# Reordering the software-pipelined loop of a gated cross-attention and MoE-LoRA kernel, and moving two subtractions from GpSimd to VectorE

**Profiler page.** One profiled execution on the slowest core, in us unless ns is written; L12 is line 12 of the kernel. 1 busy time (PEld: TensorE's weight loads), 2 busy tenths in 40 slices (PEclk: granted clock), 3 DMA queues, 4 the chain that ended last, 5 costly groups with the idle time before them and its releaser, 6 DMA issues.

```text
span 1241.2 us, 33237 instructions
## 1 busy us (share of the span) xinstructions
PE 1135.3 (91%) x12560; PEld 829.3 (67%) x12560; DVE 1014.4 (82%) x1986; ACT 815.3 (66%) x1816; POOL 366.9 (30%) x263
## 2 busy tenths in 40 slices
PE   5459899999999999999999999999999999999997
PEld 4346676766676776767676676767667666776764
DVE  5767988889798888979798897979889788878754
ACT  4547586767758576775857677585767758577442
POOL 4340333312333331333333123333313233330300
PEclk9998899999999999999999999999999999999998
DMA  8351140302003030210303020030303104020000
GB/s 243 100 204 40 48 137 19 120 34 102 34 17 135 17 119 34 102 34 23 129 17 119 34 102 34 19 134 17 119 34 102 37 14 135 0 86 20 1 18 18
DMA packets 43686, 85.32 MB, mean 69 GB/s; under 512 B 6176, under 2 KB 14976, under 8 KB 43520
## 3 DMA queue, kind: packets, MB, share of 16 engines
q1 hardware_dynamic: 43648, 84.80, 20.5%
HBM read 76.15 MB, written 8.63 MB: 68 GB/s over the span
## 4 chain that ended last, share of the span: by engine, by line
PE 29%; DVE 28%; ACT 24%; issue 14%; POOL 1%; DMA 1%; DVEq 1%; ACTq 1%; SPq 0%; POOLq 0%
PE hid L912 13%; PE y L912 10%; ACT hid L446 6%; ACT decay L492 4%; DVE hid L620 4%; ACT gv_h L468 4%; DVE hid L618 4%; PE u_lora L912 2%; DVE C_l L646 2%; DVE gv_l L630 2%; PE ring L912 2%; ACT C_h L504 2%; DVE Ct L642 2%; DVE x L688 2%; DVE st L669 2%
## 5 line engine op out<-in xcount | busy, mean ns | idle before, releaser
L912 PE MATMUL hid<-xT_h,w_h 128*128 128x256 f16 x1024 | 281.4, 275 | 3.6 <-ACT hid L446 1.9
L912 PE MATMUL hid<-xT_l,w_h 128*128 128x256 f16 x1024 | 281.1, 275 | 0.0
L912 PE MATMUL hid<-xT_h,w_l 128*128 128x256 f16 x1024 | 281.1, 274 | 0.0
L446 ACT ACTIVATE hid<-hid,b1s 128x256 f32<-128x256 f32 x512 | 205.8, 475 | 61.1 <-DVE gv_l L630 37.1
L912 PE MATMUL y<-w_h,gv_h 128*128 128x512 f16 x512 | 197.2, 385 | 0.0
L912 PE MATMUL y<-w_l,gv_h 128*128 128x512 f16 x512 | 196.8, 384 | 0.0
L466 ACT ACTIVATE gv_h<-hid 128x512 f16<-128x512 f32 x128 | 80.0, 625 | 159.5 <-DVE hid L618 159.5
L912 PE MATMUL u_lora<-a,gv_h 128*128 128x128 f16 x1024 | 152.1, 222 | 19.1 <-ACT gv_h L468 8.9
L646 DVE TENSOR_TENSOR C_l<-Ct,C_h 128x512 f16<-128x512 f32 x128 | 108.9, 893 | 60.5 <-ACT C_h L504 57.1
L912 PE MATMUL y<-w_h,gv_l 128*128 128x512 f16 x512 | 149.2, 380 | 0.0
L492 ACT ACTIVATE decay<-decay,acol 128x128 f32<-128x128 f32 x480 | 144.7, 386 | 5.9 <-DMA decay<-mscr 5.7
(11 more groups left out here) (193 smaller groups left out, 2515.3 us busy)
## 6 DMA issues: line engine op xcount, KB each, us to landing
decay<-mscr SPq DMA_DIRECT2D x60, 512.0 KB, 5.5
xin<-in_x SPq DMA_DIRECT2D x16, 512.0 KB, 3.5
kin<-in_ctx_T SPq DMA_DIRECT2D x16, 512.0 KB, 8.8
vin<-in_ctx_tok SPq DMA_DIRECT2D x16, 512.0 KB, 3.6
xres<-in_x SPq DMA_DIRECT2D x16, 512.0 KB, 8.1
out<-xoo SPq DMA_DIRECT2D x16, 512.0 KB, 2.8
stage<-in_w1t SPq DMA_DIRECT2D x3, 1024.0 KB, 5.0
xoo<-in_w2t SPq DMA_DIRECT2D x2, 1024.0 KB, 10.0
```

Of the source, the lines that this page charges most:

```text
L446: act.activation(hid[:, int(second), i % 2, k * T:(k + 1) * T], H[i % 2][:, k * T:(k + 1) * T], ACT.Gelu_apprx_tanh, bias=b1s[:, 2 * i + k ...
L912: return pe.matmul(out_, l, r, start=start, stop=stop, skip_group_check=True)
```

**Starting point.**

| | before |
|---|---|
| time, median of 3 | 1244.13 us |
| profiled execution | 1242.88 us |
| its span | 1241.2 us |
| TensorE matmuls busy | 1135.3 us (91%) |
| VectorE busy | 1014.4 us (82%) |
| ScalarE busy | 815.3 us (66%) |
| GpSimd busy | 366.9 us (30%) |
| granted TensorE clock, mean | 0.987 |

**Reference program.**

```python
x = x + tanh(g_xattn) * mlstm(layernorm(x), ctx, ctx)      # q = layernorm(x), k = v = ctx
x = x + tanh(g_ffn) * ffn(layernorm(x))

# mlstm, 16 heads of 32:
ig, fg = [q, k, v] @ Wi + bi, [q, k, v] @ Wf + bf
log_D  = cumulated log_sigmoid(fg), causal, + ig
D      = exp(log_D - max_log_D)
C      = (q k^T / sqrt(32)) * D
h      = C / (max(|sum C|, exp(-max_log_D)) + 1e-6) @ v    # then a norm per head, times ln_scale

# ffn, 8 experts of rank 8, top 2:
base1 = x @ W1.T + b1                                      # 512 -> 2048
for k in range(2):
    h   = gelu(base1 + 2 * (u1 of expert k) @ B1)
    y   = h @ W2.T + b2 + 2 * (u2 of expert k) @ B2
    res += w_topk[k] * y
```

**Modification.** On GpSimd the two subtractions that make the low parts of the values (`vaug[1]`) and of the keys (`kT[1]`) are gone; VectorE does them, the values in step 0 and the keys at the end of step 4. On ScalarE the first evacuation of step 4 goes ahead of the step's first GELU, and the table load for the gates goes ahead of the high parts of step 5's hidden values. On VectorE `decayed` is split into `weighted` and `low_parts`, and in step 3 `weighted(m, 2)` goes ahead of `rests`. In step 7 the sums of step 6 are made ahead of x1's normalisation. On TensorE x1's eight transposes leave the end of step 7 and go into step 0 of the next pass, between the high and the low products of step 6 (`second` is split into `second_high` and `second_low`).

```diff
--- before.py
+++ after.py
@@ -379,6 +379,8 @@
 
                     if past(m - 1):
                         pool.wait_ge(av_p.sem, av_p.at(m - 1, 4))
+                        apart(pool, m - 1, passed)
+                        pool.wait_ge(xn_d.sem, xn_d.at(m - 1, 2))
                     apart(pool, m - 1, passed)
                     pool.wait_ge(ld_v.sem, ld_v.at(m, 16))
                     apart(pool, m, passed)
@@ -390,10 +392,6 @@
                     apart(pool, t, passed)
                     pool.tensor_tensor(pe_[:, :], euler[:, :], ex[:, :], ALU.pow).then_inc(ro_e.sem, 1)
                 if ok(m):
-                    pool.wait_ge(cp_v.sem, cp_v.at(m, 1))
-                    apart(pool, m, passed)
-                    pool.tensor_tensor(vaug[1][:, :, :, 0:DH], v4, vaug[0][:, :, :, 0:DH], ALU.subtract)\
-                        .then_inc(cp_v.sem, 1)
                     causal(m, 0)
                 if ok(p):
                     pool.wait_ge(ln1.sem, ln1.at(p, 3))
@@ -415,9 +413,6 @@
                     pool.wait_ge(ld_k.sem, ld_k.at(p, 16))
                     apart(pool, p, passed)
                     pool.tensor_copy(kT[0][:, :, :], kin[:, :, :]).then_inc(cp_k.sem, 1)
-                    pool.wait_ge(cp_k.sem, cp_k.at(p, 1))
-                    apart(pool, p, passed)
-                    pool.tensor_tensor(kT[1][:, :, :], kin[:, :, :], kT[0][:, :, :], ALU.subtract).then_inc(cp_k.sem, 1)
                 if ok(m):
                     for b in range(2):
                         pool.wait_ge(po_d[b].sem, po_d[b].at(m, 6))
@@ -538,10 +533,9 @@
                             act.preload_act_table_set("gelu_apprx_tanh_and_others")
                     if i == 4 and ok(m):
                         c_high(m, 2)
+                        evacuate(m, 0)
                     if i != 1 and ok(t):
                         gelu(t, i, False)
-                    if i == 4 and ok(m):
-                        evacuate(m, 0)
                     if i == 4 and ok(m):
                         c_high(m, 4)
                     if i == 3 and ok(t):
@@ -580,13 +574,14 @@
                         squares(m, 0)
                     if i == 2 and ok(m):
                         decays(m, ((2, range(4, 8)),))
+                    if i == 6 and ok(p):
+                        act.preload_act_table_set("natural_log_exp_and_others")
                     if i >= 1 and ok(t):
                         hi(t, i - 1)
                     if i == 2 and ok(m):
                         decays(m, ((3, range(8)),))
                     if i == 6 and ok(p):
 
-                        act.preload_act_table_set("natural_log_exp_and_others")
                         act.wait_ge(gat_s.sem, gat_s.at(p, 2))
                         act.activation(gt[:, 1, :], gt[:, 0, :], ACT.Exp).then_inc(gat_e.sem, 1)
                         act.wait_ge(gat_e.sem, gat_e.at(p, 1))
@@ -629,7 +624,7 @@
                 dve.wait_ge(hi_a.sem, hi_a.at(n, 2 * i + 2))
                 tt(gv[1][:, i % 2, 0, :], h0, gv[0][:, i % 2, 0, :], ALU.subtract).then_inc(lo_d.sem, 1)
 
-            def decayed(m, r0):
+            def weighted(m, r0):
 
                 for r in (r0, r0 + 1):
                     dve.wait_ge(qk_p.sem, qk_p.at(m, r + 1))
@@ -641,7 +636,11 @@
                     d = decay[:, r // 4].rearrange("p (c q) s -> p q c s", q=4)[:, r % 4]
                     stt(Ct[:, r % 2], R[r % 2][:, :].rearrange("p (c s) -> p c s", c=4), SC, d,
                         ALU.mult, ALU.mult).then_inc(c_d.sem, 1)
+
+            def low_parts(m, r0):
+
                 for r in (r0, r0 + 1):
+                    dve.wait_ge(c_d.sem, c_d.at(m, r + 1))
                     dve.wait_ge(c_hi.sem, c_hi.at(m, r + 1))
                     tt(Cs[1][:, r % 4], Ct[:, r % 2], Cs[0][:, r % 4], ALU.subtract).then_inc(c_lo.sem, 1)
 
@@ -787,10 +786,15 @@
                             stt(xoo[:, b, :], b2g[:, :], c2[:, b:b + 1], x1[:, b, :], ALU.mult, ALU.add)\
                                 .then_inc(xo_d.sem, 1)
                     if i in (3, 4) and ok(m):
-                        decayed(m, 4 * (i - 3))
+                        weighted(m, 4 * (i - 3))
+                        low_parts(m, 4 * (i - 3))
                     if i == 4 and ok(m):
                         center(m, 0)
-                        decayed(m, 6)
+                        weighted(m, 6)
+                        low_parts(m, 6)
+                    if i == 4 and ok(p):
+                        dve.wait_ge(cp_k.sem, cp_k.at(p, 1))
+                        tt(kT[1][:, :, :], kin[:, :, :], kT[0][:, :, :], ALU.subtract).then_inc(cp_k.sem, 1)
                     if i == 6 and ok(m):
                         scaled(m, 0)
                         residual(m, 0)
@@ -815,6 +819,8 @@
                         if past(p - 1):
                             dve.wait_ge(dec_a.sem, dec_a.at(p - 1, 4))
                         tt(acol[:, :], G[:, 320:352], gb[:, 0:HB], ALU.add).then_inc(mx_d.sem, 1)
+                    if i == 7 and ok(t):
+                        sums(t, 6)
                     if i == 7 and ok(m):
                         dve.wait_ge(rs2.sem, rs2.at(m, 2))
                         for b in range(2):
@@ -840,9 +846,13 @@
                             apart(dve, p - 1, passed)
                             dve.bn_aggr(bn[:, 0, 0, 6:8], bn[:, 0, 0, 0:6])
                             dve.bn_aggr(bn[:, 0, 1, 6:8], bn[:, 0, 1, 0:6]).then_inc(ln1.sem, 1)
+                        if ok(m):
+                            dve.wait_ge(cp_v.sem, cp_v.at(m, 1))
+                            tt(vaug[1][:, :, :, 0:DH], vin[:, :, :].rearrange("p b (h e) -> p b h e", e=DH),
+                               vaug[0][:, :, :, 0:DH], ALU.subtract).then_inc(cp_v.sem, 1)
                         if ok(t):
                             router(t, True)
-                    elif ok(t):
+                    elif i < 7 and ok(t):
                         sums(t, i - 1)
                     if i == 6 and ok(p):
 
@@ -850,11 +860,13 @@
                         stt(gb[:, :], G[:, 0:4 * NH], 1.0 / WS, bg[:, :], ALU.mult, ALU.add).then_inc(gat_s.sem, 1)
                         dve.wait_ge(gat_s.sem, gat_s.at(p, 1))
                         stt(gt[:, 0, :], gb[:, HB:], -1.0, gb[:, HB:], ALU.mult, ALU.min).then_inc(gat_s.sem, 1)
+                    if i == 3 and ok(m):
+                        weighted(m, 2)
                     if i > 0 and ok(t):
                         rests(t, i - 1)
 
                     if i == 3 and ok(m):
-                        decayed(m, 2)
+                        low_parts(m, 2)
                     if i == 3 and ok(p):
                         dve.wait_ge(rs1.sem, rs1.at(p, 2))
                         for b in range(2):
@@ -955,7 +967,7 @@
                         last = lora2(i, k, b, what, a)
                 return last
 
-            def second(n, i):
+            def second_high(n, i):
 
                 pe.wait_ge(hi_a.sem, hi_a.at(n, 2 * i + 1))
                 for k in range(2):
@@ -967,6 +979,9 @@
                         if i == 0 and k == 0 and past(n - 1):
                             pe.wait_ge(y_d.sem, y_d.at(n - 1, b + 1))
                         lora2(i, k, b, 0, 0)
+
+            def second_low(n, i):
+
                 pe.wait_ge(lo_d.sem, lo_d.at(n, 2 * i + 1))
                 for k in range(2):
                     for b in range(2):
@@ -1008,7 +1023,17 @@
                         scores(m, 4, t)
                     if i == 0:
                         if ok(u_):
-                            second(u_, NS - 2)
+                            second_high(u_, NS - 2)
+                        if ok(t):
+                            for b in range(2):
+                                pe.wait_ge(xn_d.sem, xn_d.at(t, b + 1))
+                                if ok(m):
+                                    pe.wait_ge(qt_l.sem, qt_l.at(m, b + 1))
+                                for c in range(DC):
+                                    last = pe.transpose(R[b][:, c * P:(c + 1) * P], uc[:, b, c * P:(c + 1) * P], ident[:, :])
+                                last.then_inc(xt_p.sem, 1)
+                        if ok(u_):
+                            second_low(u_, NS - 2)
                         if ok(t):
 
                             pe.wait_ge(xt_l.sem, xt_l.at(t, 2))
@@ -1090,7 +1115,8 @@
                             pe.wait_ge(w_hi.sem, ready(i // 2 + (3, 4, 5)[i // 2 - 1]))
                             pe.wait_ge(w_lo.sem, ready(i // 2 + (3, 4, 5)[i // 2 - 1]))
                         if ok(t):
-                            second(t, i - 2)
+                            second_high(t, i - 2)
+                            second_low(t, i - 2)
                         if i == 6 and ok(p):
 
                             if ok(m):
@@ -1109,14 +1135,6 @@
                             last.then_inc(gat_p.sem, 1)
                         if i == 7 and ok(t):
                             delta(t, NS - 1)
```

(8 more changed lines are left out.)

**After the run.** Run time went down by 1.2%.

The changed kernel takes 1228.99 us (median of 4, 1227.95 to 1231.59) against 1243.3 us before: a ratio of 0.9884 (95% interval 0.986 to 0.9909), so 14.3 us faster. The profiled execution took 1228.72 us, its span is 1227.0 us.

The account below looks back on a forecast made before the run. TensorE was taken to bound the loop, with at most 3.19 us of idle time to win in each of some 15 passes, about 48 us. Terms 21 + 10 - 9 = 22 us gave 1222 us, range 1200 to 1243 us.

Parts of the forecast that it names:

- the sum's three terms: Whole kernel: 21 us from TensorE's waits, plus 10 us at the end of a pass, minus 9 us for VectorE's added subtractions.
- The three waits: TensorE's waits for gt 17.5 us, Ct 13.8 us and u 10.5 us, 41.8 us together; about half, 21 us, expected back.
- Step 6: End of a pass: sums no longer behind x1's normalisation, transposes later; 0.7 us gain counted for each pass, 10 us in all.
- 2.2 us: VectorE's chain at the pass end: the normalisation's 1.11 us wait and two operations of 0.53 us, no longer ahead of the sums.
- The two subtractions on VectorE: VectorE takes them from GpSimd: 2.8 us for each pass, charged at 0.6 us a pass, a cost of 9 us.
- the 1.4 us of the estimate: VectorE's subtraction length, estimated from 0.69 us for 128x512: two of 128x1024 are 2.8 us for each pass.
- The strongest way to be slower: Sums of steps 4 and 5 1.4 us late, base products waiting about 1 us for xT, gains halved: 1255 us; slower 0.13.

**Why the prediction was right, and where its terms were wrong.**

The main cause of the faster kernel is the three reorderings on ScalarE and VectorE (the first evacuation ahead of a GELU, the table load ahead of the high parts, the second pair of Ct ahead of the low parts). Alone they took the kernel from 1244.5 to 1224.95 us, a pass from 72.06 to 70.97 us. In front of the decayed scores Ct and of the first evacuation u TensorE waited 0.66 and 0.36 us in each pass and no longer does; in front of the forget gates gt it waits 0.31 instead of 0.73 us; a new wait of 0.34 us for C_l, the low part of Ct, takes some of this back. The three were not run one by one, so the share of each is read from these waits.

The forecast was 1222 us within 1200 to 1243 us, faster; it came out at 1228.99 us. But two of the sum's three terms had the wrong sign.

- **The three waits: half of 41.8 us, 21 us.** Near: 19.5 us with the reorderings alone. The size is in part luck. Some 18 of the 41.8 us lie in the first 155 us of the kernel and stay there; in the loop the three waits are 1.75 us a pass, of which 1.09 us net are won. About 3.3 us more come from the clock, which the sum did not have: two passes of the profile before are each some 1.65 us longer at a lower granted clock, and no such pass is left with the reorderings (last section).
- **Step 6 (its sums early, x1's transposes late): a gain of 10 us.** Wrong in sign. The prediction took 2.2 us off VectorE's chain and counted 0.7 us of it, the rest being lost because the transposes come later. What is lost is about as guessed: moving the transposes takes a pass from 69.65 to 71.22 us, 1.57 us. What is won was mis-sized. Sums ahead of the normalisation take a pass from 70.54 to 69.65 us, only 0.89 us: TensorE had waited 0.74 us in that place, and little more than that could be won there. The 2.2 us were also misread: 1.11 us of them, taken for a wait, lay within the first operation of the normalisation, which ran 1.25 us beside GpSimd's cast of the values and takes 0.55 us when the cast is held back. Together step 6 costs 0.68 us a pass, 8.8 us of the kernel (1220.22 us without it). By halves: the early sums gain 13.1 us (1220.22 to 1207.12), the moved transposes cost 21.9 us (1207.12 to 1228.99).
- **The two subtractions on VectorE: a cost of 9 us.** Wrong in sign. They were priced by their own length, and that was near (1.22 and 1.20 us against the 1.4 us of the estimate). What was left out is that the same subtraction on GpSimd held VectorE up: two operations for C_l took 3.23 us beside it and 1.29 us without it. The key subtraction moved alone takes a pass from 72.06 to 71.33 us. All of GpSimd's part alone (both subtractions moved, the cast of the values held back) gains 9.2 us (1235.26 us); on top of the reorderings 4.7 us (1224.95 to 1220.22).

With the measured terms in place of the guessed ones the sum is 19.5 + 4.7 - 8.8 = 15.4 us; 14.3 us were measured against the kernel before timed beside the change. That the terms add up proves nothing by itself, as the kernels differ by one part at a time. The forecast of 22 us was near because the errors of two terms, 18.8 us too much and 13.7 us too little, nearly cancelled: that was luck.

The strongest way to be slower that the prediction named had two steps: the base products of the next pass wait about 1 us for xT, and the sums of steps 4 and 5 come 1.4 us late behind the key subtraction. The first came in part: TensorE waits 0.48 us for xT in each pass, and this wait is a piece of what step 6 costs. The second did not: the sums of step 4 start 43.93 us behind the first base product of their pass before and 43.59 us after, those of step 5 49.77 and 49.55 us.

Why TensorE waits for xT and for zsp, the router's output, is shown by the kernel in which the transposes alone were put back to the end of step 7: both waits are gone from its passes. Behind the high products, the transposes leave only the low products of step 6 to cover copy and subtraction, and ScalarE and VectorE run in order: while they stand before xT with nothing to do (2.85 and 2.03 us in each pass), the last GELU, the 20 decay operations, the router and zsp all wait behind them. TensorE loses 0.64 us at xT, meets the late zsp some 7 us behind that and loses another 0.95 us there. Step 6 alone, in the kernel before, costs more, 17.7 us (1262.16 us): the early sums there ran into GpSimd's cast, and one of TensorE's two waits that they should have closed, 0.33 us, stayed. It stayed open why the wait for gt falls by 0.31 to 0.42 us only.

**What to carry to other kernels.**

Price a reordering on an engine that runs in order by the wait of the limiting engine at the place that it feeds, not by the length that it takes off a chain; then ask what stands behind the moved operation on every engine that consumes it, for a late producer holds up all of that queue and shows a step later. Before an operation is moved between VectorE and GpSimd, look in the timeline at what VectorE runs beside it: an engine can become less busy by taking the work over. And run the parts of a change by themselves: here the best kernel measured, 1207.12 us, is the change without its moved transposes.

**What the runs showed of the hardware.**

GpSimd and VectorE hold each other up in some pairs of operations and not in others. C_l reads two tensors in SBUF: beside GpSimd's subtraction of 2.51 us one of two took 2.62 us, 0.69 us otherwise, and ended 0.5 us after GpSimd's did. Ct, which reads one of its inputs from PSUM, ran at its usual 1.29 us for two beside GpSimd's cast. The Trainium skill, "SBUF — State Buffer", section "Who interferes with whom", says that a VectorE instruction with two SBUF inputs contends with a GpSimd instruction that reads SBUF, and its "Summary: rules for kernel authors" that the second one to issue fully blocks until the first finishes; the trace agrees in these pairs. It goes the other way too: the values' cast on GpSimd takes 1040 ns on average before and 1642 ns after, where it runs beside VectorE's low parts of the hidden values. And `tensor_scalar` was stretched as well, the normalisation of x1 to 866 ns on average before, where its first operation ran beside GpSimd's cast of the values, against 541 ns after. But GpSimd's power operations of 3.2 us on 16 columns did not hold up VectorE's two-input operations beside them: `hid<-hid,rb` took its 0.69 us there.

```profile
641.84 3.19 POOL L426 TENSOR_TENSOR st<-st,mhalf 128x16 f32<-128x16 f32 x1 [4.32 <-DVE st L671]
```

```profile
641.57 0.69 DVE L672 TENSOR_TENSOR uc<-uc,lnsg 128x512 f32<-128x512 f32 x1
...
643.83 0.69 DVE L618 TENSOR_TENSOR hid<-hid,rb 128x512 f32<-128x512 f32 x1
```

Both are timelines of the kernel before, GpSimd's and VectorE's: from 641.84 to 645.03 us GpSimd is in one operation, and VectorE's run through at their usual length. For this pair the page's rule does not hold as it is written, and the measurement decides.

The granted TensorE clock falls behind some of TensorE's waits. Two stretches and the passes around them, before (window, length, PE, PEld, DVE, ACT, POOL, clock, DMA), behind a pass without one:

```profile
583.45:655.51 72.06, 68.87 (x781) 50.17 (x781) 61.97 (x124) 50.17 (x114) 22.65 (x15) 1.00 0.19 66
655.51:729.22 73.71, 70.52 (x782) 50.90 (x782) 61.98 (x124) 50.18 (x114) 22.65 (x15) 0.98 0.17 64
701.24:704.65 3.41, 3.41 (x22) 1.76 (x19) 3.27 (x7) 2.23 (x5) 0.00 (x0) 0.50 0.43 154
...
945.41:1019.15 73.74, 70.55 (x781) 50.76 (x781) 61.98 (x124) 50.18 (x114) 22.64 (x15) 0.98 0.19 64
991.37:994.78 3.41, 3.41 (x15) 1.50 (x13) 3.24 (x8) 2.24 (x5) 0.00 (x0) 0.50 0.49 154
```

At 0.50 the clock is at 1.2 GHz instead of 2.4 GHz, and each such pass is 1.65 to 1.68 us longer. TensorE had just waited 0.66 us for Ct and 0.36 us for u; the wait for u ends 0.5 to 0.8 us ahead of the fall. The traces of the three other kernels that keep these two waits (GpSimd's part moved, the key subtraction moved, step 6 changed, each alone) have three such passes each, and each fall lies 0.3 to 0.8 us behind the wait for u. In the four traces without the two waits every pass from 225 us on is at 2.4 GHz. That the waits bring the falls is argued from where these lie, in one profile of each kernel; why only two or three passes of a kernel have one is not shown.
